# The causal mask of the score maxima on VectorE instead of TensorE, and mask products ahead of the score products

## The diff under test

In both layers the four mask products of the maxima go. VectorE takes the maxima with `tensor_tensor_reduce`: it adds an f32 mask table (128x512, the last n columns of it) to the scores, multiplies by -1, writes the result back to the PSUM bank, and keeps the minimum as minus the maximum. The signal to VectorE is given after the score products of each part, no longer after all products and masks. In layer 1 three identity products (128, 128 and 256 columns of mask) open the banks of the scores, and the four score products add to them; each signal to ScalarE follows its own product. Before the first score product TensorE now waits for all three exponentials of the head before. Layer 3's scores stay as they were.

```diff
@@ -821,10 +821,13 @@
                     dve.wait_ge(s["maxT"].sem, s["maxT"].now(k, h // 4))
                 for part, pieces in enumerate(MAX_PARTS):
                     dve.wait_ge(s["max_ps"].sem, s["max_ps"].now(k, 3 * h + part + 1))
+                    dve.sem_inc(passed, 1)
                     src = bank[turn_bank("max", ahead, h, part)]
                     for i, lo, n in pieces:
-                        dve.tensor_reduce(neg_max[:, i, 96 + h:97 + h], src[:, lo:lo + n], AX.X,
-                                          ALU.max, negate=True).then_inc(s["neg_max"].sem, 1)
+                        dve.tensor_tensor_reduce(src[:, lo:lo + n], src[:, lo:lo + n],
+                                                 g["causal_q"][:, T - n:T], -1.0, 3e38, ALU.add,
+                                                 ALU.min, neg_max[:, i, 96 + h:97 + h])\
+                            .then_inc(s["neg_max"].sem, 1)
 
             def normalise(k, gr):
 
@@ -1023,19 +1026,12 @@
                 pe.wait_ge(s["qm"].sem, s["qm"].now(k, h + 1))
                 if h % 4 == 0:
                     pe.wait_ge(s["qk_lo"].sem, s["qk_lo"].now(k, 2 * gr + 2))
-                outs = []
                 for part, pieces in enumerate(MAX_PARTS):
                     out = turn(k - ahead, parts, "max", ahead, h, part)
-                    outs.append(out)
                     for i, lo, n in pieces:
                         n = max(n, 256)
-                        pe.matmul(out[:, lo:lo + n], qm[0:96, h % QM, i * P:(i + 1) * P],
-                                  k4[0:96, gr, 0:n], start=lo == 0, stop=False,
-                                  skip_group_check=True)
-                for out, pieces in zip(outs, MAX_PARTS):
-                    for i, lo, n in pieces:
-                        last = pe.matmul(out[:, lo + i * P:lo + (i + 1) * P], g["ident_bf"][:, :],
-                                         g["causal_q"][:, :], start=False, stop=True,
+                        last = pe.matmul(out[:, lo:lo + n], qm[0:96, h % QM, i * P:(i + 1) * P],
+                                         k4[0:96, gr, 0:n], start=lo == 0, stop=True,
                                          skip_group_check=True)
                     last.then_inc(s["max_ps"].sem, 1)
 
@@ -1052,15 +1048,23 @@
                 gr = h // 4
                 pe.wait_ge(s["qm_max"].sem, s["qm_max"].now(b, h + 1))
                 blocks = [(0, 0, 0, T), (1, 1, 0, T - P), (2, 3, 0, 256), (2, 2, 256, 256)]
+                if not power_law:
+
+                    for c, at, n in ((0, 0, P), (1, 0, P), (2, P, 2 * P)):
+                        pe.wait_ge(s["probs"].sem, s["probs"].now(b, 3 * (h - 1) + c + 1))
+                        pe.matmul(bank[c][:, at:at + n], g["ident_bf"][:, :],
+                                  g["causal_k"][:, 0:n], start=True, stop=False,
+                                  skip_group_check=True)
                 for c, kb, lo, n in blocks:
-                    if kb != 2:
-
+                    if power_law and kb != 2:
                         pe.wait_ge(s["probs"].sem, s["probs"].now(b, 3 * (h - 1) + c + 1))
-                    pe.matmul(bank[c][:, lo:lo + n], k4[:, gr, kb * P:(kb + 1) * P],
-                              qm[:, h % QM, T - n:T], start=lo == 0, stop=False,
-                              skip_group_check=True)
-                for c, kb, lo, n in blocks:
-                    if power_law:
+                    last = pe.matmul(bank[c][:, lo:lo + n], k4[:, gr, kb * P:(kb + 1) * P],
+                                     qm[:, h % QM, T - n:T], start=power_law and lo == 0,
+                                     stop=not power_law, skip_group_check=True)
+                    if not power_law and kb != 3:
+                        last.then_inc(s["s_ps"].sem, 1)
+                if power_law:
+                    for c, kb, lo, n in blocks:
 
                         at = 0 if kb == 3 else P
                         pe.matmul(bank[c][:, lo:lo + n], g["ident_r"][:, :],
@@ -1069,13 +1073,8 @@
                         last = pe.matmul(bank[c][:, lo:lo + n], g["ident_r"][:, :],
                                          g["decay_lo"][:, at:at + n], start=False, stop=True,
                                          skip_group_check=True)
-                    else:
-                        at = lo + (P if kb == 3 else 0)
-                        last = pe.matmul(bank[c][:, at:at + P], g["ident_bf"][:, :],
-                                         g["causal_k"][:, :], start=False, stop=True,
-                                         skip_group_check=True)
-                    if kb != 3:
-                        last.then_inc(s["s_ps"].sem, 1)
+                        if kb != 3:
+                            last.then_inc(s["s_ps"].sem, 1)
 
             def times_values(k, gr, n):
 
@@ -2114,8 +2113,9 @@
         select[e, e] = select[32 + e, e] = 1
     return {
         "c_ident": np.eye(P, dtype=np.float32),
-        "c_causal_q": np.where(p[None, :] > p[:, None], NEG, 0).astype(np.float32),
-        "c_causal_k": np.where(p[:, None] > p[None, :], NEG, 0).astype(np.float32),
+        "c_causal_q": np.where(np.arange(T)[None, :] - (T - P) > p[:, None], NEG,
+                               0).astype(np.float32),
+        "c_causal_k": np.tile(np.where(p[:, None] > p[None, :], NEG, 0), (1, 2)).astype(np.float32),
         "c_head_mask": head,
         "l0_select": select.reshape(P, -1),
         "c_decay": decay_table(),
...
+    g["causal_q"] = sb("causal_q", [P, T], F32)
+    g["causal_k"] = sb("causal_k", [P, 2 * P], BF16)
...
-            dve.tensor_copy(g["causal_q"][:, :], raw[:, 0, :])
-            dve.tensor_copy(g["causal_k"][:, :], raw[:, 1, :])
+            dve.tensor_copy(g["causal_k"][:, :], raw[:, :])
...
```

More of the change, by code:

```diff
@@ L2145, in load_constants @@
     g["ident_bf"] = sb("ident_bf", [P, P], BF16)
-    g["causal_q"] = sb("causal_q", [P, P], BF16)
-    g["causal_k"] = sb("causal_k", [P, P], BF16)
+    g["causal_q"] = sb("causal_q", [P, T], F32)
+    g["causal_k"] = sb("causal_k", [P, 2 * P], BF16)
     g["head_mask"] = sb("head_mask", [P, H], F32)
@@ L2166, in load_constants @@
     with ExitStack() as tmp:
-        raw = tmp.enter_context(nc.sbuf_tensor("raw_mask", [P, 2, P], F32))
+        raw = tmp.enter_context(nc.sbuf_tensor("raw_mask", [P, 2 * P], F32))
         raw_tri = tmp.enter_context(nc.sbuf_tensor("raw_tri", [P, P], F32))
@@ L2173, in load_constants @@
         block = tmp.enter_context(nc.Block())
-        loads = [(g["ident"][:, :], dram["c_ident"]), (raw[:, 0, :], dram["c_causal_q"]),
-                 (raw[:, 1, :], dram["c_causal_k"]), (g["head_mask"][:, :], dram["c_head_mask"]),
+        loads = [(g["ident"][:, :], dram["c_ident"]), (g["causal_q"][:, :], dram["c_causal_q"]),
+                 (raw[:, :], dram["c_causal_k"]), (g["head_mask"][:, :], dram["c_head_mask"]),
                  (raw_dec[:, :], dram["c_decay"]), (raw_tri[:, :], dram["c_tri"]),
```

## The computation

```python
logits = jnp.einsum('bqhd,bkhd->bhqk', q, k)
causal_mask = jnp.triu(jnp.ones((s, s), bool), 1)
logits = jnp.where(causal_mask, -jnp.inf, logits) * scale
att = jax.nn.softmax(logits, axis=-1)
out = jnp.einsum('bhqk,bkhd->bqhd', att, v).reshape(b, s, d)
return out @ out_w + out_b
```

## The kernel as it stood

| what | before |
|---|---|
| time, median of 3 | 2645.78 us (2644.28 to 2650.92) |
| the profiled execution | 2649.08 us, span 2647.3 us |
| TensorE (PE) busy | 2162.0 us, 82% |
| TensorE weight loads (PEld) busy | 1677.8 us, 63% |
| VectorE (DVE) busy | 1613.9 us, 61% |
| ScalarE (ACT) busy | 1077.6 us, 41% |
| GpSimd (POOL) busy | 1005.6 us, 38% |
| row maxima, L826, 1024 instructions | 430.7 us of VectorE |
| mask products of the maxima, L1037, 1024 instructions | 104.7 us of TensorE |
| mask products of the scores, L1074 (layer 1), 512 instructions | 51.5 us of TensorE |
| transposed maxima, L1046, 256 instructions | 42.4 us of TensorE, 82.7 us idle before them |

### Profiler output for the unedited kernel

How to read it: one execution, slowest core, us unless ns; L and a number is a source line. 1 busy time by engine, 2 the same in 40 slices (tenths; PEclk the granted TensorE clock), 3 DMA queues, 4 the chain that set the end, 5 groups by cost and what they waited for, 6 DMA issues and landing times. The chain is left out here.

```text
span 2647.3 us, 47074 instructions
## 1 busy us (share of the span) xinstructions
PE 2162.0 (82%) x13742; PEld 1677.8 (63%) x13743; DVE 1613.9 (61%) x3399; ACT 1077.6 (41%) x2211; POOL 1005.6 (38%) x1101
## 2 busy tenths in 40 slices
PE   3888888877689988999964787856999999999994
PEld 2556555555566666667963565645777777777994
DVE  5777877777556565564456777776545555544444
ACT  2333333333155555555542323221444444444663
POOL 3222232332245544543543343432343434342444
PEclk9999899888599999999986887775999999999997
DMA  7100000001000000001230000010000000000223
GB/s 253 58 0 0 0 0 0 0 0 44 35 10 10 11 9 9 9 12 57 74 109 14 0 0 0 0 52 34 9 10 7 9 7 8 7 9 19 64 69 124
DMA packets 43013, 75.62 MB, mean 29 GB/s; under 512 B 8950, under 2 KB 32502, under 8 KB 41974
## 3 DMA queue, kind: packets, MB, share of 16 engines
q1 hardware_dynamic: 29500, 52.71, 6.0%
q0 software_dynamic: 9216, 19.94, 2.3%
q10 hardware_dynamic: 4224, 2.10, 0.3%
HBM read 52.70 MB, written 35.00 MB: 33 GB/s over the span
## 5 line engine op out<-in xcount | busy, mean ns | idle before, releaser
L826 DVE TENSOR_REDUCE neg_max<-psum 128x1 f32<-128x512 f32 (+3 forms) x1024 | 430.7, 483 | 394.6 <-PE psum L1037 394.3
L563 ACT ACTIVATE probs<-psum 128x384 f32<-128x384 f32 (+1 forms) x768 | 348.7, 527 | 279.1 <-PE psum L1069 171.4
L447 POOL TENSOR_SCALAR qm<-q,head_mask 16x512 fp32r<-16x512 f32 x256 | 175.6, 697 | 546.6 <-ACT q L542 297.0
L1032 PE MATMUL psum<-k,qm 96*128 96x256 f32 (+2 forms) x1024 | 238.0, 349 | 34.0 <-DVE neg_max L826 19.8
L494 POOL DMA_INDIRECT y_rows<-probs,to_row x160 | 154.8, 968 | 194.9 <-ACT probs L632 166.9
L1059 PE MATMUL psum<-qm,k 128*128 128x256 f32 (+2 forms) x1024 | 226.3, 343 | 0.3 <-ACT probs L563 0.3
L438 POOL TENSOR_SCALAR qm<-q,head_mask 96x512 fp32r<-96x512 f32 x256 | 178.5, 701 | 104.3 <-DVE q L795 90.4
L1032 PEld LDWEIGHTS psum<-k,qm 96*128 96x128 f32 x1024 | 176.5, 195 | 62.3 <-issue 20.2
L1059 PEld LDWEIGHTS psum<-qm,k 128*128 128x128 f32 x1024 | 176.3, 191 | 49.4 <-issue 24.2
L1091 PE MATMUL psum<-probs,vs 128*32 128x512 f32 (+3 forms) x2048 | 190.3, 445 | 0.0
L1524 ACT ACTIVATE silu<-psum 128x512 f32<-128x512 f32 x136 | 81.2, 597 | 228.3 <-PE psum L165 226.6
(11 more groups left out here) (266 smaller groups left out, 4968.1 us busy)
## 6 DMA issues: line engine op xcount, KB each, us to landing
xs<-sorted SPq DMA_DIRECT2D x84, 144.0 KB
probs<-y_rows SPq DMA_DIRECT2D x32, 256.0 KB, 4.1
wup<-l_wup SPq DMA_DIRECT2D x2, 2048.0 KB, 7.8
wdn<-l_wdn SPq DMA_DIRECT2D x2, 2048.0 KB, 7.7
y_rows<-probs,to_row POOLq DMA_INDIRECT x160, 2.2
stage<-l_wup SPq DMA_DIRECT2D x17, 128.0 KB, 2.2
x_res<-L_attn_x ACTq DMA_DIRECT2D x8, 256.0 KB, 6.4
sorted<-tok,place POOLq DMA_INDIRECT x128, 2.3
```

Of the source, the lines that this page charges most:

```text
L447: pool.tensor_scalar(qm[96:112, h % QM, :], q4[96:112, gr, :].bitcast(F32), g["head_mask"][96:112, h:h + 1], 1.0, ALU.mult, ALU.mult).then ...
L563: act.activation(probs[:, h % RH, at:at + n], bank[c][:, lo:lo + n], ACT.Exp, scale=float(HD) ** -0.5).then_inc(s["probs"].sem, 1)
L826: dve.tensor_reduce(neg_max[:, i, 96 + h:97 + h], src[:, lo:lo + n], AX.X, ALU.max, negate=True).then_inc(s["neg_max"].sem, 1)
L1032: pe.matmul(out[:, lo:lo + n], qm[0:96, h % QM, i * P:(i + 1) * P], k4[0:96, gr, 0:n], start=lo == 0, stop=False, skip_group_check=True)
```

## A guess before measuring

TensorE was taken to set the pace where the change acts. 52 us from 192 heads without transposition plus 16 us from 64 with one gave 68 us: 2578 us, range 2545 to 2645 us.

## Timing with the edit

Run time went down by 1.6%.

| | before | changed |
|---|---|---|
| time, median of 4 | 2648.35 us (2644.28 to 2656.43) | 2605.86 us (2603.88 to 2606.51) |
| ratio | | 0.9835, 95% interval 0.9809 to 0.986 |
| the profiled execution | 2649.08 us, span 2647.3 us | 2605.25 us, span 2603.3 us |

The change made the kernel 42.5 us faster. The page of the changed kernel: busy time by engine, two rows of its costliest groups (busy, mean ns, idle before), and the queues that carry instructions (packets, MB).

The account below looks back on a forecast made before the run.

Parts of the forecast that it names:

- TensorE's freed time: TensorE loses the maxima's four mask products: 0.27 us gained in each of 192 heads without transposition, 52 us.
- an earlier start of VectorE: In the 64 transposing heads, VectorE's reductions begin about 0.45 us after the first product, not 1.00: 0.55 us earlier.
- the new instruction's time: On VectorE, only a fixed addition to the reduction's time: 0.07 to 0.08 us for each of four passes.
- the change to the next kind of product: On TensorE, some of the mask products' 0.33 us may be this switch, so only 0.27 us counted.
- The transposing heads: 64 heads where TensorE waits for VectorE's maxima: 0.55 us earlier start less 0.3 us leaves 0.25 us each, 16 us.
- The longer chain: VectorE's four new instructions in a transposing head take 0.3 us more than the four reductions.
- The reordered masks of layer 1's scores: Layer 1's score mask products keep their 512 columns and only move; ScalarE is far from bounding: nothing counted.
- strongest way to a slower kernel: New instruction takes twice the reduction's time, 3.36 us a head: about 2690 us; chance of slower by over 0.3%: 0.13.

## Looking back

### Why the prediction came out as it did

The forecast was 2578 us, 68 us faster, from TensorE's freed time and an earlier start of VectorE; the kernel became 42.5 us faster (2648.35 to 2605.86). The direction and the mechanism were right, the sum was too large: it had no term for a loss of 14.5 us in VectorE's loop, and it put the worth of VectorE's earlier start too high; a gain of about 7 us that it did not have made up for part of this.

**Main cause of the gain.** The mask products of the maxima left TensorE, which sets the pace: the shortest head of layer 3 went from 3.59 to 3.35 us, and 0.24 us in each of the 192 heads without a transposition makes 46 us. This is kept because VectorE now also starts after the first score product, in layer 3 0.60 us after that product began instead of 0.93. With the masks gone but VectorE released by the last product, the shortest head still took 3.35 us, but the kernel took 2680.82 us, 33 us more than the 2647.78 us of the kernel before measured beside it; the new instruction's longer time has a part in that, as no run has the late release with the old instruction. With the early release alone, masks still on TensorE, it took 2627.33 us, 23 us less than 2650.76. With both, and the loss below taken away, 2590.96 us, 59.8 us less than the 2650.76 us measured beside it.

**The term that was missing, 14.5 us.** The forecast counted the new instruction's time; that the longer loop might have to be fetched again stood in no term. On VectorE the loop over the sequences grew from 170 to 282 instructions, and in layer 3 five of its passes began with a stretch of up to 5.0 us, 23.7 us together, in which VectorE had nothing to execute, right behind the loop's branch back; the two heads after the branch took 60.1 us in those passes where 45.6 us is their undisturbed time. With the loop written out the kernel took 2589.84 us; with the same loop moved by 96 instructions, 2590.96 us, and 24 instruction packets fewer were fetched. In the changed kernel two packets of 8 KB of the instruction queue fall into each of the five stretches. Layer 1 ran the same loop without such waits. The Trainium skill (Runtime: NRT & Kernel Launch, section Instruction fetch mechanics) says that most engines hold two blocks of 256 instructions and that a taken branch to code that is no longer held must fetch it before going on. The traces agree on the stall behind the branch, up to 5.0 us, and on a fetch in it; no run here shows how many instructions are held.

**TensorE's freed time: 0.27 us forecast, 0.24 us measured** in the heads of layer 3 without a transposition (3.59 to 3.35 us for the shortest), 46 us if it is counted for all 192 such heads, where 52 was forecast. In layer 1 the heads vary more; there an undisturbed sequence of 16 heads went from 62.3 to 59.1 us, in layer 3 from 75.8 to 72.4 us. The four products had held TensorE for 0.33 us; that the rest was the change to the next kind of product, as the forecast supposed, fits, but no run shows it.

**The transposing heads (the one in four in which TensorE transposes the maxima): 0.25 us forecast, 0.11 us measured** (5.09 to 4.98 us), 7 us in 64 heads instead of 16. What was mis-sized is the earlier start. It was put at 0.55 us, from a start 0.45 us after the first product; in layer 3 VectorE started 0.60 us after it instead of 0.93, 0.33 us earlier (0.41 us in the traced head of layer 1). The longer chain was put at 0.3 us and was 0.22 us in both layers: from VectorE's start to the transposition it takes 1.96 us instead of 1.74. With the old reduction put back in layer 3, masks left out, VectorE did start at 0.44 us, and such a head took 4.59 us instead of 4.97. So the new instruction costs 0.38 us there, 0.22 of them in the chain and 0.16 in the start; whether the later start is that of the instruction or of the semaphore increment that the change puts ahead of it, no run tells. In the chain, the wide pass hardly changed (699 ns against 691), the narrow ones became longer (331 ns against 279 for 128 columns), and at the end there is now a separate accumulator read of 0.14 us. The Trainium skill (VectorE: DVE Perf Modes, section Two Vector instructions with no wait between them) says that an operation that writes out its accumulator is two instructions; the trace shows the 1024 reads.

**A gain that was not forecast, about 7 us.** In the changed kernel the first sequence of layer 1 became 7.0 us shorter and that of layer 3 6.3 us, where later undisturbed ones gained 3.3. TensorE's granted clock was at its lower level in them for 27.3 us each, 34.1 and 33.4 us before; at half the clock, the 6.8 and 6.1 us less are worth an estimated 3.4 and 3.1 us. In three variants of the changed kernel (loop written out, loop moved, masks of the scores put back) the two first sequences took 66.2 to 66.7 and 75.4 to 76.1 us, near the changed kernel's 66.4 and 76.1 (73.4 and 82.4 before). With the early release alone these two stretches gained 9.7 and 6.6 us at a granted clock of 0.89 and 0.87 instead of 0.77 and 0.80. Why the clock rises sooner there stays open.

46 and 7 and 7 make 60, the 59.8 us measured without that loss in the loop; less 14.5 that leaves 45.5 us. Measured were 42.5, or 44.9 against the 2650.76 us of the kernel before that the 59.8 go by.

**The reordered masks of layer 1's scores** were forecast at nothing. With them put back the kernel took 2611.76 us (2608.0 to 2614.27), 5.9 us more than changed. The intervals of the two ratios overlap, and the time of layer 1 in the traces, 483.9 us against 478.0, was also 482.4 in a kernel whose layer 1 is that of the changed one; so a few us are possible and none is shown.

**The forecast's strongest way to a slower kernel** was a new instruction that takes twice the reduction's time, 1.68 us more a head. It did not come: VectorE's chain grew by 0.22 us a head, not 1.68.

### What to carry to other kernels

Where one engine's work moves to another, look at the wait in which the two meet: here the release after the first product decided between 60 us faster and 33 us slower. Count the instructions of a loop as well as their time: a longer body can be fetched again at each pass, seen as idle time put down to "issue" right after the branch and as more packets in the instruction queue, and writing the loop out or moving it gave back 15 us. A run that hits its forecast number can still do so for another reason; the time by head and by stage told it.

### What the runs showed of the hardware

- A VectorE loop of 282 instructions stalled for up to 5.0 us behind its branch in five passes of layer 3, with two 8 KB packets of the instruction queue in each stall; in layer 1, or after a move by 96 instructions, it did not.
- With late signals, waits of 1.80 us on TensorE, one in each transposing head, were followed by 3.4 us at 1.2 GHz in 9 of 20 such heads of layer 3, and a head of 5.39 us became one of up to 6.96 us; with waits of 1.38 us none of the 20 lost the clock.
- Between the first score product and the first pass of the maxima lay 0.60 us with the new instruction and an increment ahead of it, 0.44 us with the old reduction.
- Four mask products put between score products, instead of behind them, cost 0.14 us a head more.
